# A transformer block with routed experts on one core: peaks issued from ScalarE's queue, GpSimd's order and the filling iterations rearranged

## The chip, the cores and the metric

The kernel runs on one core of a Trainium2 chip. The metric is the device time of one execution in microseconds, as the median of three runs. Engines: PE is TensorE, DVE VectorE, ACT ScalarE, POOL GpSimd, SP SyncE; each runs its own list of instructions in order, and semaphores order them against each other.

## What is computed

Thirty-two independent batches of 256 tokens with 128 features go through an attention part and an expert part, cut here to what matters:

```python
h = layernorm(x) * (1 + ca) + sa
std_logits = einsum('bhqd,bhkd->bhqk', q, k) * scale            # 16 heads of 8
write_lines, read_lines = exterior(w1, w2), exterior(r1, r2)    # 6 normalised cross terms a head
incidence = einsum('bqhp,bkhp->bhqk', read_lines, J_write)
bias = incidence * decays ** diffs_pos * past * bias_scale
attn = softmax(where(causal, -inf, std_logits + bias))
x = x + ga * (attn @ v @ w_out.T + b_out)
h = layernorm(x) * (1 + cb) + sb
x = x + gb * sum(e: ((silu(h @ W1[e]) * (h @ W2[e])) @ W3[e]) * weight[e])   # top 2 of 8 experts
```

## The kernel before, in words

Three stages follow each other: `setup` turns the weights, `attend` runs attention and routing over the batches and scatters each token's row to its two experts, `experts` works off 136 tiles of rows. The change touches `attend` alone.

`attend` is a software pipeline written out by hand. Every engine runs the same `iterations`: bodies for b = -4 to 3 written out, a loop whose body holds two iterations (b = 4 to 27), and bodies for b = 28 to 35 written out. An iteration has eight steps, p = 0 to 7, one for each pair of heads of batch b. In a step PE makes the scores of a pair (L632 to L634, into `sc`), DVE adds the weighted incidences to them (L795), ACT takes the exponential (L1039, `PT<-sc`), and PE uses `PT` for the values. `sc` has one buffer for a pair, so a step's scores wait for the exponential of the step before: score, addition, exponential and score form a ring. I call the eight exponentials E0 to E7.

Around the ring each iteration does parts of other batches, at fixed steps (the table `JOBS` for PE, `if p == ...` elsewhere):

- batch b+4: first layer norm (`first_stats` on DVE in step 2, `inverse_std` on POOL in step 6, `normalise` on ACT in step 7).
- batch b+3: its transposition `norm` and `hT`, the line projections `lines`, their cross products on POOL (`crosses`, L1223 to L1234, step 2), their lengths (ACT, L1087 to L1092, step 5), a Newton step and `line_tok` on POOL (`line_values`, L1241 to L1251, step 5). Keys and queries (`kq`) come to `dim_val`. Since PE multiplies bf16, every value is split in three bf16 parts: for the dims, ACT converts (L1082, step 3), POOL subtracts (`dim_rest`, L1146, step 5), ACT converts (L1095, step 6), POOL subtracts (L1153, step 7).
- batch b+2: the same split of the lines: POOL `decayed` (L1259, step 0), ACT L1067 (step 0), POOL L1132 (step 1), ACT L1072 (step 2), POOL L1137 (step 3). SP stores dims and lines to `kq_rows` in DRAM and loads them back as rows into `KT`, `QF` and `QI`, 960 KB for each half of the heads.
- batch b+1: `prescores`, scores without the bias (L645 to L647, into `pre`), whose row maxima DVE takes (L807); `prescore` gives which pair in which step: pairs 0 to 6 of batch b+1 in steps 1 to 7, pair 7 of batch b in step 0. POOL splits the maxima in three parts (`split_peaks`, half 1 of batch b in step 1, half 0 of batch b+1 in step 5), PE transposes them (jobs `max1`, step 2, and `max0`, step 6), ACT negates them into `peakT` (L1011), SP copies `peakT` by DMA into three rows of the query tile (`load_peaks`, L587). The first scores of each half wait for that copy (`peak_loaded`, ahead of L632 in steps 0 and 4).
- batches b-1 to b-3: output projection, second layer norm (`inverse_std` on POOL in step 0, `normalise` on ACT in step 1), routing, and four scatters on POOL (L1210), one in each of steps 4 to 7.

SP's body is the order of its queue:

```python
load_rows(b + 1, 1 - par, 1)
load_peaks(b, par, 1)
store_lines(b + 2, par)
load_peaks(b + 1, 1 - par, 0)
load_rows(b + 2, par, 0)
store_dims(b + 3, 1 - par)
```

Iterations b = -4 to -1 have no ring; they fill the pipeline.

Of the kernel before, what the change touches and what calls it, by code (L numbers as in the profile page):

```python
# [9 lines left out]
ALU = mybir.AluOpType  # L10
# [97 lines left out]

def prescore(b, p):

    return (b, p + 7) if p < 1 else (b + 1, p - 1)
# [303 lines left out]
def attend(nc, whole, stack, sb, sem, signal, v):  # L415
# [6 lines left out]
    with stack.enter_context(ExitStack()):  # L422
# [63 lines left out]
            sem(n) for n in ("sp_settled", "dve_settled", "pool_settled", "act_settled", "pe_settled", "init"))  # L486
        stats, var, rstd, shift, normed = signal("stats", 2), signal("var"), signal("rstd"), signal("shift"), signal("normed")
# [34 lines left out]

        def diagonal(bank_pair, n):

            return bank_pair[:, n, :].rearrange("p (t k) -> p t k", t=2)[:, :, 0:P]
# [9 lines left out]
        with nc.Block() as block:  # L535
            @block.sync
            def _(sp):
# [5 lines left out]
                def slots(par, kq, rows):  # L543

                    if rows == "raw":
                        return kq_rows[par][kq, RAW0:TOP].rearrange("(s r) h t -> (r h) s t", s=NS)
                    main = kq_rows[par][kq, 0:RAW0].rearrange("(s r) h t -> r h s t", s=NS)
                    main = main[0:DH] if rows == "dims" else main[DH:NM]
                    return main.rearrange("r h s t -> (r h) s t")

# [5 lines left out]

                def store_dims(jb, par):

                    hold(dim_low, jb)
                    for kq in range(2):  # L560
                        spread(slots(par, kq, "dims"), dim_part[:, :, kq], kq, dims_stored.sem)

                def store_lines(jb, par):

                    hold(line_low, jb)
                    for kq in range(2):
                        half = slice(kq * P, kq * P + P)
                        spread(slots(par, kq, "raw"), line_part[:, :, kq * T:(kq + 1) * T], kq, lines_stored.sem)
                        spread(slots(par, kq, "decayed")[:, :, half], line_part[:, :, 2 * T + kq * P:2 * T + (kq + 1) * P], kq, lines_stored.sem)

# [13 lines left out]
                def load_peaks(jb, par, half):  # L584

                    hold(used[f"max{half}"], jb)
                    sp.dma_start(QF[par][TOP:TOP + 3, 8 * half:8 * half + 8, :], peakT[half][:]).then_inc(peak_loaded[half].sem, 16)  # L587

                def body(b, par):
                    if live(b + 1):  # L590
                        load_rows(b + 1, 1 - par, 1)
                    if live(b):
                        load_peaks(b, par, 1)
                    if live(b + 2):
                        store_lines(b + 2, par)
                    if live(b + 1):
                        load_peaks(b + 1, 1 - par, 0)
                    if live(b + 2):
                        load_rows(b + 2, par, 0)
                    if live(b + 3):  # L600
                        store_dims(b + 3, 1 - par)
# [11 lines left out]
            def _(pe):  # L613
# [137 lines left out]
                def body(b, par):  # L751
                    for p in range(8):
# [33 lines left out]
            def _(dve):  # L786
                def body(b, par):
                    for p in range(8):
# [10 lines left out]
                        if p == 7 and live(b) and live(b + 1):  # L799
                            weigh(b + 1, 0)  # L800
                        pb, pp = prescore(b, p)
                        if live(pb):
# [7 lines left out]
                            if pp % 4 == 3:  # L810
                                wait(dve, maxed, pb, 4 * half + 4)
                                nc.vector.reduce_max(peak[half][:, :, 3], peak[half][:, :, 1:3], AX.X).then_inc(peaked.sem, 1)
                        extras(b, par, p)

                def bank_copies(b, p):

                    if p == 3 and live(b - 3):
# [5 lines left out]
                          .then_inc(used["rank"].sem, 1)  # L823
                def weigh(b, p):
# [158 lines left out]
            def _(act):  # L983
                def evacuate(name, jb, par):
# [63 lines left out]
                def body(b, par):  # L1048
                    for p in range(8):
# [8 lines left out]
                        if p == 4 and live(b):  # L1058
                            heads_out(b, 0)
                        small = [(name, off) for slot, _, name, off, bk in JOBS if slot == p and live(b + off)]  # L1060
# [7 lines left out]
                        if p == 1 and live(b - 2):  # L1068
                            normalise(b - 2, shift2, rs2, nb2, xhat2, ready["norm2"], normed2)
                        if p == 2 and live(b + 2):  # L1070
                            wait(act, line_rested, b + 2)
                            nc.scalar.activation(line_part[:, 1, :], line_rest[:], ACT.Copy).then_inc(line_mid.sem, 1)  # L1072
# [20 lines left out]
                        if p == 6 and live(b + 3):  # L1093
                            wait(act, dim_rested, b + 3)
                            nc.scalar.activation(dim_part[:, 1], dim_rest[:], ACT.Copy).then_inc(dim_mid.sem, 1)  # L1095
                        if p == 7 and live(b + 4):
                            normalise(b + 4, shift, rs1, nb1, xhat, ready["norm"], normed)

# [22 lines left out]
            def _(pool):  # L1121
                def body(b, par):
                    for p in range(8):
                        if p == 0 and live(b + 2):
                            decayed(b + 2)
# [4 lines left out]
                        if p == 1 and live(b + 2):  # L1130
                            wait(pool, line_high, b + 2)
                            nc.gpsimd.tensor_tensor(line_rest[:], line_val[:], line_part[:, 0, :], ALU.subtract).then_inc(line_rested.sem, 1)  # L1132
                        if p == 2 and live(b + 3):
                            crosses(b + 3)
# [418 lines left out]
```

## Time and profile before

| | us |
|---|---|
| median of 3 runs | 1282.61 (1281.86 to 1282.81) |
| profiled execution, its own time | 1280.0 |
| its span | 1278.2 |
| busy in the span: PE | 1007.1 (79%) |
| DVE | 915.7 (72%) |
| POOL | 847.1 (66%) |
| ACT | 730.3 (57%) |
| TensorE clock granted, mean | 0.959 |

The span begins with the first instruction and ends with the last; what the execution took beside it is 1.8 us. Busy time is the time in which an engine worked on an instruction; a share of the whole span mixes stages with different limits, so the stages have to be read apart. The first exponential of batch 0 starts at 96.99 us, the last of batch 31 at 941.52; the experts follow.

### The profile page before, as it was taken

How to read it: one execution, taken by the hardware profiler on the slowest of the kernel's cores; microseconds unless marked ns; L12 is line 12 of the kernel's file. 1: busy time of each engine (PE TensorE's matmuls, PEld its weight loads, DVE VectorE, ACT ScalarE, POOL GpSimd, SP SyncE). 2: the span in 40 equal slices, each digit the busy share in tenths (PEclk: the TensorE clock that was granted, in tenths of full speed). 3: DMA queues.
4: the chain of work that ended last, by engine and by line, in shares of the span. 5: the costliest groups of instructions: out<-in, count | busy, mean ns of one | idle time of the engine just before them, and what ended most of it. 6: DMA issues, size and time to landing. Idle time of an engine off the chain costs nothing. (4 is left out here: it accounts for less than half of the span.)

```text
span 1278.2 us, 33824 instructions
## 1 busy us (share of the span) xinstructions
PE 1007.1 (79%) x9409; PEld 781.5 (61%) x9410; DVE 915.7 (72%) x2382; ACT 730.3 (57%) x1612; POOL 847.1 (66%) x1493
## 2 busy tenths in 40 slices
PE   2358898888888888888888888888860988888867
PEld 1236676666666666666666666666640777777753
DVE  6028898888888787888887888889844455555436
ACT  2336777666666676666766666676442444444430
POOL 6666678888778787787887778786332455555540
PEclk9999999999999998999999999999975999999998
DMA  9056555555546554545555446555314222222229
GB/s 281 25 150 174 149 136 157 154 154 138 138 124 164 144 153 123 153 132 148 158 147 142 133 127 169 142 148 156 77 34 126 64 75 73 73 74 74 66 68 365
DMA packets 205990, 169.09 MB, mean 132 GB/s; under 512 B 56945, under 2 KB 183409, under 8 KB 205809
## 3 DMA queue, kind: packets, MB, share of 16 engines
q1 hardware_dynamic: 194400, 143.21, 42.1%
q0 software_dynamic: 8704, 18.04, 4.7%
q10 hardware_dynamic: 2832, 7.20, 1.5%
q8 instruction: 25, 0.41, 0.1%
q14 instruction: 29, 0.23, 0.1%
HBM read 90.81 MB, written 76.78 MB: 131 GB/s over the span
## 5 line engine op out<-in xcount | busy, mean ns | idle before, releaser
L807 DVE TENSOR_REDUCE peak<-pre 128x6 f32<-128x768 f32 x256 | 243.2, 950 | 83.3 <-PE pre L647 83.1
L1039 ACT ACTIVATE PT<-sc 128x768 f32<-128x768 f32 x256 | 206.6, 807 | 159.9 <-DVE sc L795 156.7
L1528 POOL DMA_INDIRECT yab<-y_out,xt x136 | 130.1, 957 | 137.5 <-DVE y_out L1474 100.3
L632 PE MATMUL sc<-queries,KT 128*128 128x256 bf16 x512 | 143.3, 280 | 95.3 <-DMA queries<-peakT 46.1
L795 DVE TENSOR_TENSOR sc<-sc,tt 128x512 f32<-128x512 f32 x256 | 176.9, 691 | 42.7 <-PE sc L634 37.5
L828 DVE TENSOR_TENSOR tt<-inc,decay 128x512 f32<-128x512 f32 x256 | 173.9, 679 | 0.3 <-PE inc L621 0.3
L1210 POOL DMA_INDIRECT xg<-stage,slot_i x128 | 133.9, 1046 | 58.5 <-issue 39.8
L647 PE MATMUL pre<-causal,identb 128*128 128x256 bf16 x512 | 142.7, 279 | 0.0
L634 PE MATMUL sc<-identb,causal 128*128 128x256 bf16 x512 | 141.9, 277 | 0.0
L646 PE MATMUL pre<-KT,queries 120*128 120x256 bf16 x512 | 141.7, 277 | 0.0
L632 PEld LDWEIGHTS sc<-queries,KT 128*128 128x128 bf16 x512 | 50.1, 98 | 143.9 <-ACT PT L1039 71.5
L645 PE MATMUL pre<-KT,queries 120*128 120x128 bf16 x512 | 115.2, 225 | 17.3 <-DMA QI<-kq_rows 11.2
L633 PE MATMUL sc<-queries,KT 128*128 128x128 bf16 x512 | 113.5, 222 | 0.0
L1438 ACT ACTIVATE silu<-up 128x256 f32<-128x256 f32 x136 | 52.3, 384 | 107.0 <-PE up L1374 91.0
L1481 DVE TENSOR_TENSOR hid<-silu,up 128x256 f32<-128x256 f32 x136 | 57.2, 421 | 77.5 <-ACT silu L1438 49.9
L621 PE MATMUL inc<-QI,KT 128*128 128x128 bf16 x1024 | 101.3, 223 | 0.0
L1390 PE MATMUL y<-w,hidT 128*128 x544 | 86.4, 282 | 12.7 <-ACT hidT L1448 10.3
L1223 POOL TENSOR_TENSOR outer<-lines 128x256 f32<-128x256 f32 x128 | 88.8, 726 | 7.6 <-ACT lines L1003 7.6
L661 PE MATMUL pv<-PT,VP 128*32 128x256 f32 x1024 | 87.4, 405 | 1.3 <-ACT PT L1039 1.3
L1390 PEld LDWEIGHTS y<-w,hidT 128*128 128x128 f32 x544 | 72.0, 193 | 18.2 <-issue 18.2
L621 PEld LDWEIGHTS inc<-QI,KT 128*128 128x128 bf16 x1024 | 80.5, 100 | 3.4
L1474 DVE TENSOR_SCALAR y_out<-y,xt 128x128 f32<-128x128 f32 x136 | 47.1, 346 | 41.2 <-PE y L1390 27.7
(263 smaller groups left out, 2809.6 us busy)
## 6 DMA issues: line engine op xcount, KB each, us to landing
KT<-kq_rows SPq DMA_DIRECT2D x64, 480.0 KB
queries<-kq_rows SPq DMA_DIRECT2D x64, 336.0 KB
kq_rows<-dim_part SPq DMA_DIRECT2D x64, 192.0 KB, 2.2
kq_rows<-line_part SPq DMA_DIRECT2D x64, 144.0 KB
QI<-kq_rows SPq DMA_DIRECT2D x64, 144.0 KB
xt<-xg SPq DMA_DIRECT2D x136, 65.0 KB
kq_rows<-dim_part SPq DMA_DIRECT2D x64, 128.0 KB, 2.1
kq_rows<-line_part SPq DMA_DIRECT2D x64, 96.0 KB
```

Source lines behind the costliest of these rows:

```text
L621: last = nc.tensor.matmul(inc[:, n, t, :], KT[par][:, h, blk], QI[par][:, h, blk], start=True, stop=True)
L632: nc.tensor.matmul(sc[:, n, 0:T], KT[par][:, h, 0:P], QF[par][:, h, :], start=True, stop=False)
L634: last = nc.tensor.matmul(diagonal(sc, n), causal[:], identb[:].unsqueeze(1).broadcast_to([P, 2, P]), start=False, stop=True)
L646: nc.tensor.matmul(pre[:, n, P:3 * P], QF[par][0:TOP, h, P:T], KT[par][0:TOP, h, :], start=False, stop=False)
L647: last = nc.tensor.matmul(diagonal(pre, n), identb[:], causal[:].unsqueeze(1).broadcast_to([P, 2, P]), start=False, stop=True)
L795: nc.vector.tensor_tensor(diag, diag, tt[p % 2][:], ALU.add).then_inc(added.sem, 1)
L807: nc.vector.reduce_max(peak[half][:, i:i + 2, 0:3], pre[:, :, 0:3 * P].rearrange("p n (g k) -> p n g k", g=3), AX.X)\
L828: nc.vector.tensor_tensor(tt[p % 2][:], inc[:], decay[:, 2 * p:2 * p + 2, :].unsqueeze(2).broadcast_to([P, 2, NT, P]), ALU.mult).then_inc( ...
L1039: nc.scalar.activation(PT[p % 4][:], sc[:, :, 0:3 * P], ACT.Exp).then_inc(exped.sem, 1)
L1210: nc.gpsimd.indirect_dma_start(xg[0:E * CAP, :], bass.IndirectOffsetOnAxis(slot_i[:, t, k:k + 1], 0), stage[par][:, t, k, :], None).then_i ...
L1390: last = nc.tensor.matmul(y[r % 2][:, 0:D], hidT[r % 2][:, m * P:(m + 1) * P], w3[:, span(e, 1), m, :].rearrange("p e d -> p (e d)"), star ...
L1528: nc.gpsimd.indirect_dma_start(yab, bass.IndirectOffsetOnAxis(xt[r][:, D:D + 1].bitcast(i32), 0), y_out[r % 8][:], None).then_inc(y_sent[r ...
```

## The change

- **Peaks.** `load_peaks` on SP goes away; ACT issues the same copy right behind `peakT`, after waiting for that evacuation (steps 2 and 6).
- **SP's body** becomes `load_rows(b + 1, half 1)`, `store_dims(b + 2)`, `store_lines(b + 2)`, `load_rows(b + 2, half 0)`: the dims are stored in the next body.
- **POOL's order.** `split_peaks(b, 1)` comes ahead of the second norm's `inverse_std`, which moves from step 0 to step 1; the last dims split moves from step 7 to step 1 of the next iteration; the dims' remainder moves behind the first norm's `inverse_std` in step 6; the four scatters now stand in steps 4, 5, 6 and 6.
- **ACT's order.** The second conversion of the dims moves from step 6 to step 7, the second norm's `normalise` from step 1 to step 2.
- **Filling iterations** (b < 0). The cross products, Newton steps and splits run on DVE instead of POOL (`fill`), the second line conversion one step earlier.
- **First pre-scores.** In iteration -1 all eight pairs of batch 0 are done, in steps 0 to 7 and ahead of PE's other jobs of a step; iteration 0 has none in step 0.

Its core as a diff:

```diff
+def first_ahead(b):
+
+    return isinstance(b, int) and b == -1
+
+
 def prescore(b, p):
 
+    if first_ahead(b):
+        return b + 1, p
+    if isinstance(b, int) and b == 0 and p < 1:
+        return NB, p
     return (b, p + 7) if p < 1 else (b + 1, p - 1)
...
                 def body(b, par):
                     if live(b + 1):
                         load_rows(b + 1, 1 - par, 1)
-                    if live(b):
-                        load_peaks(b, par, 1)
                     if live(b + 2):
+                        store_dims(b + 2, par)
                         store_lines(b + 2, par)
-                    if live(b + 1):
-                        load_peaks(b + 1, 1 - par, 0)
-                    if live(b + 2):
                         load_rows(b + 2, par, 0)
-                    if live(b + 3):
-                        store_dims(b + 3, 1 - par)
...
+                        pb, pp = prescore(b, p)
+                        if first_ahead(b):
+                            prescores(pb, 1 - par, pp)
                         jobs(b, par, p, 0)
-                        pb, pp = prescore(b, p)
-                        if live(pb):
+                        if live(pb) and not first_ahead(b):
                             prescores(pb, par if p < 1 else 1 - par, pp)
...
+                def fill(b, p):
+
+                    if p == 0 and live(b + 2):
+                        decayed(dve, nc.vector, b + 2)
+                        dim_last(dve, nc.vector, b + 2)
+                    if p == 1 and live(b + 2):
+                        line_remainder(dve, nc.vector, b + 2)
+                        line_last(dve, nc.vector, b + 2)
+                    if p == 3 and live(b + 3):
+                        crosses(dve, nc.vector, b + 3)
+                    if p == 5 and live(b + 3):
+                        line_values(dve, nc.vector, b + 3)
+                        dim_remainder(dve, nc.vector, b + 3)
...
                         nc.scalar.activation(peakT[half][:], B[0:24, 0:T], ACT.Copy, scale=-1.0).then_inc(done, 1)
+                        wait(act, used[name], jb)
+                        settle(act, act_settled)
+                        act.dma_start(QF[par][TOP:TOP + 3, 8 * half:8 * half + 8, :], peakT[half][:])\
+                           .then_inc(peak_loaded[half].sem, 16)
...
-                        if p == 1 and live(b - 2):
+                        if p == 2 and live(b + 2) and not filling(b):
+                            line_second(b + 2)
+                        if p == 2 and live(b - 2):
                             normalise(b - 2, shift2, rs2, nb2, xhat2, ready["norm2"], normed2)
...
-                        if p == 6 and live(b + 3):
+                        if p == 7 and live(b + 3):
                             wait(act, dim_rested, b + 3)
...
-                        if p == 0 and live(b - 2):
-                            inverse_std(b - 2, var2, mv2, ve2, nm2, norm_step2, rs2, rstd2, nb2, shift2, normed2)
+                        if p == 0 and live(b + 2) and not filling(b):
+                            decayed(pool, nc.gpsimd, b + 2)
                         if p == 1 and live(b):
                             split_peaks(b, 1)
...
+                        if p == 1 and live(b + 2) and not filling(b):
+                            dim_last(pool, nc.gpsimd, b + 2)
+                        if p == 1 and live(b - 2):
+                            inverse_std(b - 2, var2, mv2, ve2, nm2, norm_step2, rs2, rstd2, nb2, shift2, normed2)
```

The functions `crosses`, `line_values`, `decayed`, `line_remainder`, `line_last`, `dim_remainder` and `dim_last` hold the statements that stood in POOL's body, with the engine as an argument.

On POOL, the end of an iteration of batch b (here the one ahead of the loop), from the line tokens to the last scatter; `line_tok`, `dim_rest` and `dim_part` belong to batch b+3, `ve`, `nm`, `rs` and `nb` to the first norm of batch b+4, `xg` is a scatter, `stage<-ids` numbers the rows of batch b-2. Before:

```order
L1251 TENSOR_TENSOR line_tok<-cross,newton 128x384
L1146 TENSOR_TENSOR dim_rest<-dim_val,dim_part 128x512
L1210 DMA xg<-stage,slot_i 66560x130
L1161 TENSOR_SCALAR ve<-mv 128x2
L1162 TENSOR_SCALAR nm<-mv 128x2
L1165 TENSOR_TENSOR rs<-ve,neg_half 128x2
L1167 TENSOR_TENSOR nb<-nm,rs 128x2
L1210 DMA xg<-stage,slot_i 66560x130
L1189 COPY stage<-ids 128x4
L1153 TENSOR_TENSOR dim_part<-dim_rest,dim_part 128x512
L1210 DMA xg<-stage,slot_i 66560x130
```

and now:

```order
L578 TENSOR_TENSOR line_tok<-cross,newton 128x384
L1316 DMA xg<-stage,slot_i 66560x130
L1267 TENSOR_SCALAR ve<-mv 128x2
L1268 TENSOR_SCALAR nm<-mv 128x2
L1271 TENSOR_TENSOR rs<-ve,neg_half 128x2
L1273 TENSOR_TENSOR nb<-nm,rs 128x2
L604 TENSOR_TENSOR dim_rest<-dim_val,dim_part 128x512
L1316 DMA xg<-stage,slot_i 66560x130
L1295 COPY stage<-ids 128x4
```

The dims' remainder moved behind a scatter and the inverse deviation; the last dims split left this place, and one scatter moved up ahead of the Newton step.

On ACT, steps 1 and 2 of the same iteration: `PT` is an exponential, `lines` an evacuation, `xhat` the second norm of batch b-2, `peakT` the evacuated maxima, `line_part` the second line conversion, `egap` a routing step. Before:

```order
L1039 ACTIVATE PT<-sc 128x768
L1003 ACTIVATE lines<-bank 128x512
L1105 ACTIVATE xhat<-x_all,nb,rs 128x128 x2
L1039 ACTIVATE PT<-sc 128x768
L1011 ACTIVATE peakT<-bank 24x256
L1072 ACTIVATE line_part<-line_rest 96x768
L1077 ACTIVATE egap<-top 128x1 x2
```

and now:

```order
L1137 ACTIVATE PT<-sc 128x768
L1097 ACTIVATE lines<-bank 128x512
L1137 ACTIVATE PT<-sc 128x768
L1105 ACTIVATE peakT<-bank 24x256
L1108 DMA queries<-peakT 3x8x256
L1201 ACTIVATE line_part<-line_rest 96x768
L1209 ACTIVATE xhat<-x_all,nb,rs 128x128 x2
L1176 ACTIVATE egap<-top 128x1 x2
```

The issue of the peaks and the normalisation came between E2 and the exponential that follows.

## Rows read from the trace of the kernel before

**Rows 1.** Busy by stretch: length, PE, PEld, DVE, ACT, POOL, PEclk, DMA, GB/s.

```profile
60.00:100.00 40.00, 20.97 (x113) 15.55 (x114) 13.40 (x25) 15.50 (x32) 25.09 (x48) 0.91 0.56 146
...
220.00:860.00 640.00, 547.31 (x5849) 422.48 (x5847) 540.25 (x1356) 437.85 (x870) 512.16 (x963) 0.98 0.54 146
...
482.00:484.00 2.00, 2.00 (x21) 1.03 (x22) 0.85 (x2) 1.71 (x3) 1.10 (x1) 0.50 0.75 202
```

**Rows 2.** Waits, 300 to 800 us: who, for whom: total, times, longest.

```profile
PE sc L632 <- DMA queries<-peakT: 28.7, 18, 2.3
```

**Rows 3.** Timeline of ACT, exponentials: start, duration, instruction [idle before it <-releaser].

```profile
194.52 0.81 ACT L1039 ACTIVATE PT<-sc 128x768 f32<-128x768 f32 x1
...
441.02 0.79 ACT L1039 ACTIVATE PT<-sc 128x768 f32<-128x768 f32 x1
...
447.81 0.81 ACT L1039 ACTIVATE PT<-sc 128x768 f32<-128x768 f32 x1 [0.38 <-DVE sc L795]
...
450.59 0.81 ACT L1039 ACTIVATE PT<-sc 128x768 f32<-128x768 f32 x1 [0.33 <-DVE sc L795]
...
457.92 0.81 ACT L1039 ACTIVATE PT<-sc 128x768 f32<-128x768 f32 x1 [0.64 <-DVE sc L795]
...
467.39 0.81 ACT L1039 ACTIVATE PT<-sc 128x768 f32<-128x768 f32 x1
...
487.51 0.81 ACT L1039 ACTIVATE PT<-sc 128x768 f32<-128x768 f32 x1 [0.89 <-DVE sc L795]
...
496.78 0.79 ACT L1039 ACTIVATE PT<-sc 128x768 f32<-128x768 f32 x1
...
849.64 0.79 ACT L1039 ACTIVATE PT<-sc 128x768 f32<-128x768 f32 x1
```

**Rows 4.** Timeline of SP's queue and PE: peaks, rows, waiting scores.

```profile
436.02 0.74 SPq L587 DMA_DIRECT2D queries<-peakT  x1
...
438.74 0.10 PEld L632 LDWEIGHTS sc<-queries,KT 128*128 128x128 bf16 x1 [0.60 <-DMA queries<-peakT]
...
452.88 0.27 PE L632 MATMUL sc<-queries,KT 128*128 128x256 bf16 x1 [1.06 <-DMA queries<-peakT]
...
473.08 0.35 SPq L580 DMA_DIRECT2D KT<-kq_rows  x1
...
475.12 0.77 SPq L587 DMA_DIRECT2D queries<-peakT  x1
...
480.30 0.37 PE L632 MATMUL sc<-queries,KT 128*128 128x256 bf16 x1 [2.34 <-DMA queries<-peakT]
```

**Rows 5.** Timeline of POOL, end of batch 13's iteration.

```profile
459.60 0.32 POOL L1241 TENSOR_TENSOR newton<-newton,norm_half 128x64 f32<-128x64 f32 x1 [1.30 <-ACT newton L1092]
...
462.13 1.15 POOL L1146 TENSOR_TENSOR dim_rest<-dim_val,dim_part 128x512 f32<-128x512 f32 x1
...
463.44 1.03 POOL L1210 DMA_INDIRECT xg<-stage,slot_i  x1 [0.17 <-issue]
...
464.55 0.23 POOL L1161 TENSOR_SCALAR ve<-mv 128x2 f32<-128x2 f32 x1
...
465.97 0.19 POOL L1167 TENSOR_TENSOR nb<-nm,rs 128x2 f32<-128x2 f32 x1
```

**Rows 6.** Timeline of ACT and DVE, steps 0 and 1 of batch 13.

```profile
444.64 0.84 ACT L1067 ACTIVATE line_part<-line_val 96x768 bf16<-96x768 f32 x1 [1.61 <-POOL line_val L1259]
...
445.49 0.96 DVE L807 TENSOR_REDUCE peak<-pre 128x6 f32<-128x768 f32 x1 [1.21 <-PE pre L647]
...
447.00 0.70 DVE L795 TENSOR_TENSOR sc<-sc,tt 128x512 f32<-128x512 f32 x1
```

**Rows 7.** Timeline of ACT, steps 1 to 3 of batch 13.

```profile
446.56 0.87 ACT L1105 ACTIVATE xhat<-x_all,nb,rs 128x128 f32 x2
...
448.51 0.36 ACT L1011 ACTIVATE peakT<-bank 24x256 bf16<-24x256 f32 x1
...
452.81 0.63 ACT L1082 ACTIVATE dim_part<-dim_val 128x512 bf16<-128x512 f32 x1
```

More of the change, by code:

```diff
@@ L521, in attend, with slots, crosses @@
             .rearrange("p k (t x) -> p k t x", t=NT)[:, :, :, 0:2 * triple]
+        def slots(par, kq, rows):
+            if rows == "raw":
+                return kq_rows[par][kq, RAW0:TOP].rearrange("(s r) h t -> (r h) s t", s=NS)
+            main = kq_rows[par][kq, 0:RAW0].rearrange("(s r) h t -> r h s t", s=NS)
+            main = main[0:DH] if rows == "dims" else main[DH:NM]
+            return main.rearrange("r h s t -> (r h) s t")
+        def crosses(eng, ops, jb):
+            wait(eng, used["lines"], jb)
+            wait(eng, crossed, jb - 1)
+            settle(eng, crosses_settled)
+            for n in range(2):
+                p1 = lines[:, n].rearrange("p t (i h) -> p t i h", h=H)
+                p2 = lines[:, 2 + n].rearrange("p t (j h) -> p t j h", h=H)
+                for t in range(NT):
+                    last = ops.tensor_tensor(
+                        outer[:, NT * n + t].rearrange("p (i j) h -> p i j h", i=PD),
+                        p1[:, t].unsqueeze(2).broadcast_to([P, PD, PD, H]), p2[:, t].unsqueeze(1).broadcast_to([P, PD, PD, H]),
+                        ALU.mult)
+            last.then_inc(outered.sem, 1)
+            wait(eng, outered, jb)
+            wait(eng, squares, jb - 1)
+            wait(eng, line_turn, jb - 1)
+            by_kind = outer[:].rearrange("p (k t) f h -> p k t f h", k=2)
+            ops.tensor_tensor(cross_first, by_kind[:, :, :, 1:4, :], by_kind[:, :, :, 4:13:4, :], ALU.subtract)
+            for r, (f0, f1) in enumerate(((11, 14), (13, 7), (6, 9))):
+                last = ops.tensor_tensor(cross_last[:, :, :, r, :], by_kind[:, :, :, f0, :], by_kind[:, :, :, f1, :], ALU.subtract)
+            last.then_inc(crossed.sem, 1)
@@ new lines, in decayed, with line_remainder @@
+        def decayed(eng, ops, jb):
+            wait(eng, used["lineT"], jb)
+            ops.tensor_tensor(
+                line_val[:, 2 * T:3 * T].rearrange("p (n k) -> p n k", n=2),
+                line_val[:, 0:2 * T].rearrange("p (n k) -> p n k", n=4)[:, 0:4:3, :],
+                v["line_decay"][:], ALU.mult).then_inc(line_decayed.sem, 1)
+        def line_remainder(eng, ops, jb):
+            wait(eng, line_high, jb)
+            ops.tensor_tensor(line_rest[:], line_val[:], line_part[:, 0, :], ALU.subtract).then_inc(line_rested.sem, 1)
@@ L523, in diagonal, with filling @@
+        def filling(b):
+            return isinstance(b, int) and b < 0
         def diagonal(bank_pair, n):
@@ L555, in spread @@
                         sp.dma_start(dst[:, s0:s0 + count], src).then_inc(done, 16)
[L557 to L561, printed above, removed]
                 def store_lines(jb, par):
@@ L569, in store_lines, with store_dims @@
                         spread(slots(par, kq, "decayed")[:, :, half], line_part[:, :, 2 * T + kq * P:2 * T + (kq + 1) * P], kq, lines_stored.sem)
+                def store_dims(jb, par):
+                    hold(dim_low, jb)
+                    for kq in range(2):
+                        spread(slots(par, kq, "dims"), dim_part[:, :, kq], kq, dims_stored.sem)
                 def load_rows(jb, par, half):
@@ L800, in body @@
                             weigh(b + 1, 0)
+                        if filling(b) and p < 2:
+                            fill(b, p)
                         pb, pp = prescore(b, p)
@@ L812, in body @@
                                 nc.vector.reduce_max(peak[half][:, :, 3], peak[half][:, :, 1:3], AX.X).then_inc(peaked.sem, 1)
+                        if filling(b) and p >= 2:
+                            fill(b, p)
                         extras(b, par, p)
@@ L1059, in body @@
                             heads_out(b, 0)
+                        if p == 1 and filling(b) and live(b + 2):
+                            line_second(b + 2)
                         small = [(name, off) for slot, _, name, off, bk in JOBS if slot == p and live(b + off)]
```

123 lines of the change are left out of this document (48 added, 75 removed).

## The prediction, made before any run of the changed kernel

> **What bounds the kernel now.** I read the busy time by stretch first. In the loop over batches three engines are almost equally full and none is at its limit: of 640 us PE works 547, DVE 540, GpSimd (POOL) 512, ACT 438 [rows 1]. So no engine alone sets the time; waits between them do. The rows of the waits name one that falls on PE, whose next scores need maxima that travel by DMA: 28.7 us in 18 times over 500 us [rows 2].
>
> Then I followed the eight exponentials of an iteration on ACT (E0 to E7), because each of them closes the ring score, bias, exponential. E0 of batch 4 starts at 194.52 and E0 of batch 28 at 849.64 [rows 3]: 24 loop iterations of 27.30 on average. They alternate. Batch 13 takes 467.39 - 441.02 = 26.37, batch 14 takes 29.39. The difference lies before E5: E0 to E5 is 16.90 in batch 13 and 20.12 in batch 14; E5 to the next E0 is 9.47 and 9.27.
>
> What happens there stands in the transfers [rows 4]. In batch 14 SP issues the KT rows of the next batch at 473.08 and the peaks at 475.12, behind them in the same queue; PE gets them only at 480.30 after 2.34 of waiting, 5.1 us after the issue. In batch 13 the wait is 1.06. Where no rows stand ahead (issue at 436.02, weights at 438.74) it takes 2.7. The long wait also costs clock: PE runs at 0.50 just after it [rows 1].
>
> **The change, part by part, in the loop.** Times are after E0 of an iteration, worked with batch 13's rows.
>
> *E0 to E2, no gain.* ACT now waits 1.61 for GpSimd's decayed values ahead of E1 [rows 6]. With the last split of the dims moved out of the way, GpSimd is there in time. But E2 does not come earlier: hT, which ACT evacuates ahead of that wait, the line matmuls and the pre-scores of the next batch follow one another, their reduction starts at 445.49 having waited 1.21 for PE, and the bias addition for E2 stands behind it at 447.00 on DVE [rows 6]. That chain does not hang on the decayed values; when their wait goes, this one is late next. E2 (447.81 [rows 3]) stays at +6.8.
>
> *E2 to E3, dearer.* E3 is at +9.57, with 0.33 of ACT's idle time before it [rows 3]. ACT now also issues the peaks (0.75 on SP [rows 4], and about 0.1 until the evacuation is done) and normalises for the second norm here (0.87 [rows 7]), moved from the step before. 9.57 + 0.85 + 0.87 - 0.33 = +10.96. What queues behind the issue on ACT is the second line split, this normalisation and E3. For the issue on ACT the loop has no row; it could cost nothing, if ACT's own work covers it, or twice SP's 0.75. I take SP's value, the same transfer on the other queue, and keep 0 to 1.5.
>
> *E3 to E5, the gain.* The peaks leave ACT at 6.8 + 0.70 (447.81 to 448.51) + 0.36 + 0.1 = +7.95 [rows 3, 7]. Nothing of the rows is ahead of them: their queue is ACT's, and SP, no longer held by peaks and by the dims store at the end of its body, sends both halves of the rows back to back before E0. Bounds for the way are 2.7 and 5.1 [rows 4]; I take about 3, near the free case, since the stores of the dims, now moving at that time, still share the transfer engines. They are there at +11. PE starts the scores when E3's exponential (0.81 [rows 3]) is done, at +11.8; in batch 13 that was 452.88, +11.86 [rows 4]. ACT's list behind E3 runs 2.85 (450.59 to 452.81 + 0.63 [rows 3, 7]) and gives E4 at +13.8 at the latest. From PE's start to E5 batch 13 takes 457.92 - 452.88 = 5.04; so E5 is at +16.85, in every iteration, against 16.90 and 20.12.
>
> *E5 to the next E0, a little dearer.* GpSimd starts the Newton step 1.68 after E5 and is free at 4.21, where the dims' remainder stood [rows 5]. Now a scatter takes that place (0.16 + 1.03), then the inverse deviation (464.55, right behind the scatter in the old order, to 466.16, 1.6), then the remainder (1.15): done at 5.4 + 1.65 + 1.15 = 8.2. The second dims conversion on ACT, now in step 7 ahead of the normalisation, waits for it: 0.63 (the first conversion's duration), then 0.87 for the normalisation, less the 0.1 by which an ACT instruction starts before the end of the one ahead (447.81 + 0.81 against 448.51) [rows 3, 7]. E0 follows 8.2 + 0.63 + 0.87 - 0.1 = 9.6, say 9.65, after E5, against 9.47 and 9.27. GpSimd itself has room: the split of maxima ahead of the inverse deviation frees PE nothing, as PE's transposition of the maxima stands at a fixed place behind the pre-scores.
>
> An iteration is 16.85 + 9.65 = 26.5 and all are alike: 24 x (27.30 - 26.5) = 19 us less.
>
> *Before and after the loop.* From 60 to 100 us GpSimd is busy 25.1 and DVE 13.4 of 40 [rows 1]. The change gives DVE the filling work of GpSimd. If DVE did it in half the time and all of it lay on the path, that is 12 us; but the ACT steps between stay, the rows of the first batch still have to arrive, and PE now holds its next transposition behind the first pre-scores. It could also lose some 6, if the eight reductions of about 0.96 [rows 6] queue behind the moved work. I take 3 less. The last four batches before the drain and the first four have the same peak wait and lose part of it: 2 less. The drain has the same work, the experts are untouched: 0.
>
> **Sum.** 19 + 3 + 2 = 24 us. The profiled execution took 1280.0 (span 1278.2), so it would take 1256; the median of the runs shown is 1282.61, 2.6 above it, which gives **1258 us**.
>
> **Rivals.** *Slower (17%).* The peaks may arrive as late as before, because the stores and rows of SP fill the same transfer engines. They then land at 7.95 + 5.1 = +13.05, PE waits 1.25 from +11.8, and ACT has paid its issue besides. With the clock as after 480.30 the loss grows: batch 14's E0 to E5 exceeds batch 13's by 3.22, of which the longer wait is 1.28, so up to 1.9 more. An iteration is 27.75 to 29.7, middle 28.5: 24 x 1.2 = 29 more, less 5 at the ends, about 1306. From a way of 3.85 PE waits at all; from 4.65 the iteration passes 27.3 and the kernel is slower than before. The 2.7 of the free case speaks against it, the 5.1 for it.
>
> This rival is also what a rule of the Trainium skill would make of the change: "DMA: Bandwidth & Descriptors", section "Issuing engines are not separate DMA queues", says that transfers from any issuing engine run on the same 16 DMA engines and interleave, and that issuing from several only saves sequencer time. By that rule alone the time would be this rival's, about 1306; rows 4, where 2.7 and 5.1 differ by what stood ahead in the one queue, bear it out only in part. The same page, section "Queues, rings and completion order", has each engine go round-robin between queue rows packet by packet, by which a small transfer in a row of its own passes the rows, and the sum stands; no run here has shown two hardware queues at once in the loop.
>
> *Level (13%).* The dims' remainder comes late: if GpSimd starts the Newton step some 0.8 later, because the split of maxima and a scatter now stand directly ahead of it, E5 to E0 becomes 10.45, an iteration 27.3, and the loop gives nothing; with a prologue that gains as little, about 1281. The near-equal load of the engines speaks for it; GpSimd's idle time before the Newton step in batch 13, 1.30 [rows 5], against it.
>
> *More (12%).* The issue costs ACT nothing, E5 moves to about +16, an iteration to 25.65, and the prologue gains 8: 24 x 1.65 + 10 = 50 less, 1233. DVE's 540 of 640, 23.0 an iteration, leaves room for it. That the change does not do what it says is not open: the instructions stand where it puts them.
>
> **How the numbers follow.** The forecast has 58%; its own range, with the issue at 0 to 1.5 and the prologue at its bounds, is 1240 to 1274. About 0.2% (2.6 us) is what a measurement can tell from no change. Faster: 58 + 12 and 4 of the level case, 74%. Within: 7%. Slower: 17 and 2, 19%. To hold 8 in 10 the range takes the forecast, the level case and the better half of "more": 1232 to 1285.
>
> **What would show it.** Right: no alternation between odd and even E0s, about 26.5 each; PE's wait for the peaks nearly gone and the clock at full in the loop; E3 near +11 with a queue instruction on ACT ahead of it; ACT waiting for the dims' remainder in step 7. Wrong: a peak wait at E4 in every iteration (way over 3.85), GpSimd without idle time before the Newton step, or E0 in the first batch no earlier than before.

## The result: 1338.07 us, slower

The changed kernel took 1338.07 us (median of 10 runs, 1324.86 to 1352.82) against 1282.60 before (10 runs, 1279.93 to 1284.79): a ratio of 1.0421, 95% interval 1.0386 to 1.0456. The prediction was 1258. The profiled execution of the changed kernel took 1325.16 us, span 1323.0. Ratios, here and below, leave out runs that are over 1.5% longer than the fastest of the same kernel (two of these ten; kernel 11's profiled run is another, so that it has no row in the table of the experiments).

The first look is at the stretches. Columns as in [rows 1]; the loop's stretch answers to the second row there.

```profile
60.00:100.00 40.00, 19.23 (x102) 13.89 (x103) 20.50 (x44) 12.47 (x27) 5.23 (x14) 0.75 0.62 161
220.00:860.00 640.00, 528.79 (x5577) 408.74 (x5577) 516.35 (x1298) 413.60 (x827) 485.70 (x917) 0.96 0.53 139
374.00:375.00 1.00, 1.00 (x12) 0.52 (x14) 1.00 (x2) 0.19 (x1) 0.00 (x0) 0.50 0.88 205
```

All engines do less in the same 640 us than before. So it is a wait. The waits of the changed kernel, 300 to 800 us (total, times, longest), name it:

```profile
PEld sc L706 <- DMA queries<-peakT: 43.4, 17, 5.1
PE sc L706 <- DMA queries<-peakT: 39.5, 11, 4.8
```

PE still waits for the peaks, more seldom than in [rows 2] but longer: up to 4.8 us at a time in place of 2.3. The exponentials say where. These are the E0s of batches 4, 9, 10, 11, 12 and 28:

```profile
201.68 0.81 ACT L1137 ACTIVATE PT<-sc 128x768 f32<-128x768 f32 x1 [0.58 <-DVE sc L871]
...
343.17 0.81 ACT L1137 ACTIVATE PT<-sc 128x768 f32<-128x768 f32 x1 [2.55 <-DVE sc L871]
...
374.81 0.81 ACT L1137 ACTIVATE PT<-sc 128x768 f32<-128x768 f32 x1 [3.56 <-DVE sc L871]
...
403.26 0.81 ACT L1137 ACTIVATE PT<-sc 128x768 f32<-128x768 f32 x1 [0.73 <-DVE sc L871]
...
429.49 0.79 ACT L1137 ACTIVATE PT<-sc 128x768 f32<-128x768 f32 x1
...
885.36 0.81 ACT L1137 ACTIVATE PT<-sc 128x768 f32<-128x768 f32 x1 [0.83 <-DVE sc L871]
```

The loop takes (885.36 - 201.68) / 24 = 28.49 a batch (before 27.30 [rows 3]). Batch 11 takes 26.23, batch 9 takes 31.64. In the mean E0 to E5 fell from 17.93 to 17.28, and E5 to the next E0 rose from 9.36 to 11.20. Of the 44.8 us by which the span grew, 28.6 are the loop's, 7.2 lie ahead of batch 4's E0, 7.4 in batches 28 to 31, and 1.7 behind them.

The loss is the first half's peaks, those that the next batch's E0 needs. The queues and PE in batch 9, then in batch 11:

```profile
365.34 0.34 SPq L665 DMA_DIRECT2D KT<-kq_rows  x1
365.73 0.39 SPq L666 DMA_DIRECT2D queries<-kq_rows  x1
365.89 0.74 ACTq L1108 DMA_DIRECT2D queries<-peakT  x1
...
366.17 0.35 SPq L667 DMA_DIRECT2D QI<-kq_rows  x1
...
373.10 0.28 PE L706 MATMUL sc<-queries,KT 128*128 128x256 bf16 x1 [4.84 <-DMA queries<-peakT]
...
424.02 0.75 ACTq L1108 DMA_DIRECT2D queries<-peakT  x1
...
424.86 0.01 SPq L665 DMA_DIRECT2D KT<-kq_rows  x1
...
426.30 0.10 PEld L706 LDWEIGHTS sc<-queries,KT 128*128 128x128 bf16 x1 [0.17 <-DMA queries<-peakT]
```

In batch 9 SP issues rows 0.55 us ahead of the peaks, and the peaks need 7.2 us from their issue to the scores. I call this time the way. In batch 11 the peaks come 0.84 us ahead of the rows and need 2.3. So it is in all 24 loop batches: in the 11 in which SP issued KT rows first, E7 to the next E0 took 6.1 to 7.8; in the other 13, 4.1 to 5.2. TensorE pays again behind the long wait: its clock is at 0.50 of full speed at 374 us (window above), and E0 to E1 takes 4.5, against 2.6 in batches such as 12, where it stays at 1.00.

### The profile page after: what moved, and what is told of

Its sections match the earlier page's. It is cut to its first block and busy times, and to the rows that moved or that the text cites. A ratio compares the mean times of both kernels' runs of the same rounds, so it can differ in the third digit from the quotient of the medians.

```text
span 1323.0 us, 33800 instructions
## 1 busy us (share of the span) xinstructions
PE 1016.4 (77%) x9409; PEld 789.3 (60%) x9410; DVE 933.6 (71%) x2432; ACT 726.8 (55%) x1612; POOL 815.1 (62%) x1443
## 5 line engine op out<-in xcount | busy, mean ns | idle before, releaser
L1282 POOL CAST peak_part<-peak 128x16 bf16<-128x16 f32 x64 | 13.4, 210 | 148.2 <-DVE peak L890 145.3
L550 POOL TENSOR_TENSOR outer<-lines 128x256 f32<-128x256 f32 x116 | 80.6, 725 | 0.4 <-ACT lines L1097 0.4
```

## Experiments

All ratios are against the kernel before, with 95% intervals. Batch 0's E0, batch 4's and batch 28's come from the exponentials' rows, the loop is the difference of the last two divided by 24:

| kernel | E0 of 0 | of 4 | of 28 | loop | ratio |
|---|---|---|---|---|---|
| before | 96.99 | 194.52 | 849.64 | 27.30 | 1 |
| changed | 98.12 | 201.68 | 885.36 | 28.49 | 1.0421 |
| 1 rows behind the landing | 93.73 | 201.98 | 882.06 | 28.34 | 1.0339 |
| 2 second half's rows held | 93.82 | 203.71 | 876.36 | 28.03 | 1.0250 |
| 3 peaks on SP again | 94.32 | 200.90 | 851.18 | 27.10 | 0.9994 |
| 4 before, peaks on ACT | 97.58 | 210.11 | 891.03 | 28.37 | 1.0317 |
| 5 rows behind the issue | 94.12 | 195.02 | 844.72 | 27.07 | 1.0011 |
| 6 before, peaks on ACT, ordered | 95.64 | 193.67 | 846.51 | 27.20 | 1.0006 |
| 7 the same with the first batch's part | 91.88 | 188.60 | 842.29 | 27.24 | 0.9985 |
| 8 as 5, the wait last | 95.07 | 193.69 | 838.41 | 26.86 | 0.9931 |
| 9 ordered, all on SP | 93.81 | 191.84 | 836.62 | 26.87 | 0.9893 |
| 10 before, waits first | 96.71 | 195.38 | 852.49 | 27.38 | 0.9977 |
| 12 as 9, keys ahead | 94.26 | 202.03 | 891.55 | 28.73 | 1.0362 |

Theory A ahead of the first runs: the peaks share the transfer engines with rows that stood behind them before. B: ACT issues them late. C: POOL's new order costs.

### 1. Rows wait until the peaks have landed

```diff
                     if live(b + 2):
                         store_dims(b + 2, par)
                         store_lines(b + 2, par)
+                        if live(b + 1):
+                            hold(peak_loaded[0], b + 1)
                         load_rows(b + 2, par, 0)
```

> Edit: the changed kernel, and in SP's order the first half's key rows of batch b+2 are issued only when the first half's peaks of batch b+1 have landed (one wait more on SP; peaks still on ACT's queue). Theory A (the first half's peaks, now on another queue than the rows, share the transfer engines with rows that were held behind them before): the peak wait at E0 falls from 2.3 to 4.8 us to nothing, E7 to the next E0 comes back to 4.2 us in nearly every batch, and with the other steps left as they are the loop runs at its undisturbed 26.2 to 26.5 us: 24 x (28.5 - 26.5) = 48, and some 15 outside the loop: 1260 to 1290 us. Theory B (the peaks are late because ACT issues them late or slowly): nothing changes at E0, and rows that come later can only cost: 1335 to 1360. Theory C (the loss is in the new order of POOL, not in the transfers): 1330 to 1345.

1327.22 us, ratio 1.0339 (1.0287 to 1.0391). A miss in time, yet E7 to the next E0 is 4.0 in every loop batch, as A said. The loss moved: E1 to E2 rose to 5.84 in the mean. The rows come 3.0 us behind the peaks' issue, and the pre-scores of E1 wait for them (timeline, then the waits of the loop):

```profile
481.69 0.74 ACTq L1110 DMA_DIRECT2D queries<-peakT  x1
...
484.69 0.34 SPq L665 DMA_DIRECT2D KT<-kq_rows  x1
...
492.00 0.29 PE L721 MATMUL pre<-KT,queries 120*128 120x128 bf16 x1 [1.58 <-DMA QI<-kq_rows]
```

```profile
PE pre L721 <- DMA QI<-kq_rows: 41.3, 24, 2.2
```

B and C fall: with ACT and POOL unchanged the wait at E0 is gone.

### 2. Only the second half's rows held

```diff
                     if live(b + 1):
+                        if live(b):
+                            hold(peak_loaded[0], b)
                         load_rows(b + 1, 1 - par, 1)
```

> Edit: the changed kernel, and in SP's order only the second half's key rows are held until the first half's peaks of the batch ahead of them have landed; the first half's rows stay free. It tells which rows the peaks meet. Theory A with both halves in the way (the second half's rows are issued some 1.9 us behind the peaks and still ahead of their landing): part of the wait goes, 1300 to 1325 us. Theory A with the first half's rows alone in the way (issued within 0.6 us of the peaks): no change, 1330 to 1345. Theories B and C: 1330 to 1345 as well, so that this run tells only between the two forms of A.

1317.30 us, 1.0250 (1.0190 to 1.0311), which is the range of both halves in the way. The trace gives the second half a small part of it: the mean way of the first half's peaks in the loop falls from 4.7 to 4.2 us only. E7 to the next E0 stays long in the batches in which the first half's KT rows are issued ahead of the peaks (5.6 to 7.4) and is 4.1 to 4.9 in the others, so the first half's rows matter most.

### 3. Undo one part: peaks from SP again

```diff
-                        wait(act, used[name], jb)
-                        settle(act, act_settled)
-                        act.dma_start(QF[par][TOP:TOP + 3, 8 * half:8 * half + 8, :], peakT[half][:])\
-                           .then_inc(peak_loaded[half].sem, 16)
...
                     if live(b + 1):
                         load_rows(b + 1, 1 - par, 1)
+                    if live(b):
+                        load_peaks(b, par, 1)
                     if live(b + 2):
                         store_dims(b + 2, par)
                         store_lines(b + 2, par)
+                    if live(b + 1):
+                        load_peaks(b + 1, 1 - par, 0)
+                    if live(b + 2):
                         load_rows(b + 2, par, 0)
```

> Edit: the changed kernel with the peaks issued from SP again, at the places of SP's order where they stood before; POOL's order, ACT's remainders and the first batch's pre-scores stay as changed. Theory A: the first half's peaks are ahead of the rows again, the wait at E0 is gone; the second half's peaks stand behind rows and stores again, so that the wait at E4 of 1.3 to 3 us a batch comes back: 1265 to 1295 us. Theory B says the same, since the peaks leave ACT. Theory C: 1325 to 1345, since POOL's order stays.

1286.30 us, 0.9994 (0.9972 to 1.0017): with the peaks back in SP's order the whole loss is gone, and the rest of the change is worth nothing here. E3 to E4 is 4.17, but not for the peaks. The dims' stores now stand behind them in SP's order, and ACT waits for those stores at E3. That wait is not what E4 ends on, though: in the batch shown DVE's addition for E4 (L881) stands behind the routing of an older batch and ends after ACT is free, and kernel 9 below, without the wait, has 4.22.

```profile
481.15 0.76 SPq L672 DMA_DIRECT2D queries<-peakT  x1
482.11 3.06 SPq L640 DMA_DIRECT2D kq_rows<-dim_part  x6
...
486.39 0.63 ACT L1187 ACTIVATE dim_part<-dim_val 128x512 bf16<-128x512 f32 x1 [1.52 <-DMA kq_rows<-dim_part]
...
486.51 0.70 DVE L881 TENSOR_TENSOR sc<-sc,tt 128x512 f32<-128x512 f32 x1
...
487.25 0.81 ACT L1143 ACTIVATE PT<-sc 128x768 f32<-128x768 f32 x1 [0.23 <-DVE sc L881]
```

### 4. One part alone: the kernel before, peaks on ACT

```diff
-                        load_peaks(b, par, 1)
...
-                        load_peaks(b + 1, 1 - par, 0)
...
+                        act.dma_start(QF[par][TOP:TOP + 3, 8 * half:8 * half + 8, :], peakT[half][:])\
+                           .then_inc(peak_loaded[half].sem, 16)
```

> Edit: the kernel before, with the peaks alone moved to ACT's queue; SP's order is otherwise as before. Theory A: it loses at E0 as the changed kernel does (mean of about 2 us a batch, 48 us, and more where the clock falls) and gains at E4 about 1.3 us a batch: 1295 to 1335 us. Theory C: without POOL's new order nothing is lost and the wait at E4 goes: 1250 to 1275 us. Theory B: as A, 1295 to 1335, so that A and B are told apart by the first run.

1330.63 us, 1.0317 (1.0275 to 1.0359): this part alone makes most of the loss. Here SP issues rows ahead of the peaks in all 24 loop batches, and E7 to the next E0 is 4.3 to 5.9 in all of them (before 3.32 in the mean).

### What the transfers show

The packets of the three queues in batch 9 of the changed kernel, up to 370 us and in the 2 us after it (queue: packets, MB, share of 16 engines; q1 is SP's, q10 ACT's, q0 POOL's):

```profile
q1 hardware_dynamic: 205, 0.78, 76.3%
q0 software_dynamic: 4, 0.01, 0.8%
...
q1 hardware_dynamic: 128, 0.41, 79.6%
q0 software_dynamic: 30, 0.07, 17.6%
q10 hardware_dynamic: 27, 0.01, 4.1%
```

The peaks' queue moved nothing in the first of these stretches, 4.1 us, while 0.78 MB of rows that SP had issued went by; then all its 27 packets, the first at 370.39, 4.5 us after the issue. POOL's scatter issued at 366.02 went mostly with them. In the first run, with nothing ahead (481.69), the 27 packets moved from 483.1 on.

The loop's 24 batches show where the line lies: at the end of an issue, not at its start. An issue of KT rows takes SP 0.33, one of the peaks takes ACT 0.75 (batch 14 of the changed kernel):

```profile
512.59 0.75 ACTq L1108 DMA_DIRECT2D queries<-peakT  x1
512.70 0.33 SPq L665 DMA_DIRECT2D KT<-kq_rows  x1
```

In 16 batches KT's issue ended first, and the peaks' first packet moved 2.8 to 4.7 us after the start of their issue. Five of these, batch 14 among them, are of the 13 above: KT began 0.07 to 0.41 us behind the peaks. In the other eight KT's issue ended at least 0.04 us later, and the first packet moved after 1.4 us in every one. Kernel 2's trace has the same line, with 14 late and ten at 1.4. I call this theory D: what counts is the order of issue, on whichever queue. The next runs test it.

### 5. Rows wait until the peaks have been issued

```diff
                         act.dma_start(QF[par][TOP:TOP + 3, 8 * half:8 * half + 8, :], peakT[half][:])\
                            .then_inc(peak_loaded[half].sem, 16)
+                        if half == 0:
+                            act.sem_inc(peak_sent.sem, 1)
...
+                        if live(b + 1):
+                            hold(peak_sent, b + 1)
                         load_rows(b + 2, par, 0)
```

> Edit: the changed kernel; ACT counts up a semaphore when it has issued the first half's peaks of batch b+1, and SP issues the first half's rows of batch b+2 only after that (not after the landing, as the first run had it). Theory D (from the first four runs): the transfers of the two queues are served in the order of their issue, whichever queue they are on, so that the peaks wait for 0.8 to 1.0 MB exactly in those batches in which SP's rows are issued ahead of them (E7 to the next E0 of 5.4 to 7.8 us there, 4.1 to 4.5 where the peaks come first). Then every batch takes the 26.2 us of the undisturbed ones, with the rows some 0.4 us later than there at the most: 24 x 2.0 to 2.3 = 50 us less than the changed kernel, 7 less behind the loop and 4 ahead of it: 1255 to 1275 us. Theory A (the transfers share the engines, whatever the order): rows that follow the peaks by 0.8 us still slow them: 1295 to 1330. Theory E (rows that are issued later come too late for their own pre-scores, as in the first run, where E1 to E2 took 5.2 to 6.8 us): 1285 to 1310.

1283.97 us, 1.0011 (0.9983 to 1.0040). The loss is gone by order alone, which A (1295 or more) did not expect; every E7 to the next E0 in the loop is 3.98 to 4.01. But it landed just under E's range, not in D's: the rows follow by 1.8 us, and the pre-scores wait for them.

```profile
486.65 0.74 ACTq L1111 DMA_DIRECT2D queries<-peakT  x1
...
488.42 0.34 SPq L666 DMA_DIRECT2D KT<-kq_rows  x1
...
496.83 0.23 PE L722 MATMUL pre<-KT,queries 120*128 120x128 bf16 x1 [1.46 <-DMA QI<-kq_rows]
```

### 6 and 7. The kernel before with ordered peaks on ACT, then with the first batch's part

```diff
+                        if live(b + 1):
+                            hold(peak_sent, b + 1)
                         load_rows(b + 2, par, 0)
```

This is added to kernel 4, with ACT's semaphore of kernel 5. Kernel 7 adds `first_ahead` and `fill` from the change.

> Edit: the kernel before, with the peaks on ACT's queue and SP's rows held until the first half's peaks have been issued; POOL's, ACT's and the first batch's work stay as before. Theory D: the wait at E0 is gone, E7 to the next E0 is 3.2 to 3.5 us as before, the second half's peaks are no longer behind rows and E3 to E4 takes 3.0 us in place of 4.3 in the mean: a loop of 25.2 to 26.0 us, 24 x 1.3 to 2.1 = 31 to 50 us less than before: 1232 to 1255 us; and then POOL's new order is not needed for the gain. Theory C' (the moved peaks gain only together with POOL's new order): 1275 to 1290. Theory A: 1300 to 1330.

> Edit: the run before this one plus the part of the change that concerns the first batch (its pre-scores all in the iteration ahead of it, and VectorE in POOL's place in the filling iterations); POOL's, ACT's and SP's order in the loop are those of before, apart from the peaks. Theory: the first batch's E0 comes 3 us earlier (94 in place of 97 us, as in the first three runs) and nothing else differs from the run before it: 3 us less, with at most 2 us either way from the iterations after the filling. Rival (the filling is hidden by what the loop waits for): the same time to 0.1%.

1284.13 us, 1.0006 (0.9982 to 1.0030), and 1280.68 us, 0.9985 (0.9958 to 1.0012). Kernel 6 is a miss, and the most telling one: its time lies in the range of theory C', but at E4, where I had placed the gain, PE waits for the peaks as before, not for POOL.

```profile
471.89 0.35 SPq L581 DMA_DIRECT2D KT<-kq_rows  x1
...
474.00 0.73 ACTq L1008 DMA_DIRECT2D queries<-peakT  x1
...
478.95 0.37 PE L626 MATMUL sc<-queries,KT 128*128 128x256 bf16 x1 [2.12 <-DMA queries<-peakT]
```

Issue to scores 4.95 us, with 2.12 of waiting: on a queue of their own the peaks behind the KT rows fare as in [rows 4] (5.18 and 2.34). The change gains at E4 by its order of stores: it sends the second half's KT rows 9.9 to 16.9 us ahead of these peaks in the loop, where kernel 6 has 1.6 to 2.7. Kernel 7's first E0 is 3.8 us earlier than kernel 6's, its time 3.5 less, which the intervals don't separate.

### 8. As 5, with the wait taken last

```diff
                     hold(pre_ready, jb - 1, 4 * half + 1)
+                    if behind:
+                        hold(peak_sent, jb - 1)
                     done = rows_loaded[half].sem
```

> Edit: as the fifth run (peaks on ACT's queue, the rows issued after them), but SP waits for the peaks last, behind the four other waits that stand ahead of the rows, so that the rows follow the peaks' issue by some 0.9 us in place of 1.8. Theory F (in order of issue, what counts is how soon the first half's rows follow the first half's peaks: the pre-scores at E1 end their wait on those rows, E1 to E2 4.6 us at +1.8 and 3.4 to 3.7 at +0.5): E1 to E2 falls by 0.8 us, the loop from 26.9 to 26.2 to 26.5 us a batch: 10 to 17 us less than the fifth run: 1265 to 1275 us. Rival (something else than the rows sets E2 by now, so that the time goes to the step behind it): 1280 to 1288.

1275.79 us, 0.9931 (0.9906 to 0.9956): faster than both kernels, if by 0.7% only than the one before, and 0.8 us above theory F's range. The rows follow by 0.9 us, E1 to E2 is 4.22 (4.66 in kernel 5), the clock is full through the loop:

```profile
220.00:860.00 640.00, 552.63 (x5935) 423.59 (x5934) 559.78 (x1381) 437.19 (x885) 518.98 (x979) 1.00 0.57 147
```

The loop is 26.86, though, not the 26.2 to 26.5 expected: of the pre-scores' waits for rows in the loop, 18.8 us in kernel 5, 9.2 are left.

### 9. The same order, all on SP's queue

```diff
                     if live(b + 2):
                         store_dims(b + 2, par)
+                    if live(b):
+                        load_peaks(b, par, 1)
...
                     hold(pre_ready, jb - 1, 4 * half + 1)
+                    if peaks:
+                        load_peaks(jb - 1, 1 - par, 0)
```

The rest as in kernel 3.

> Edit: all of the change except the queue: the peaks are issued from SP as in the third run, but now the dimensions' stores stand ahead of the second half's peaks (in the third run they stood behind them, and ACT waited 1.5 us for them at E3), and SP takes the waits for the first half's rows ahead of the first half's peaks, so that the rows follow those by 0.8 us. Theory F: of the third run's 27.1 us a batch, E3 to E4 falls from 4.2 to some 3 us and E1 to E2 from 4.6 to 3.7: 25.2 to 26.2 us: 1238 to 1262 us, and faster than with the peaks on ACT's queue, whose issue costs 1 us at E2 to E3 (3.85 against 2.85). Theory G (a queue of their own is worth something to the peaks beside the order): 1262 to 1280, no better than the run before this one.

1274.88 us, 0.9893 (0.9842 to 0.9944), the lowest ratio, though its interval overlaps kernel 8's. F's size missed, and the time lies in G's range; but the loop, 26.87 against kernel 8's 26.86, speaks for neither: the queue makes no difference to it, either way. ACT no longer pays for the issue (E2 to E3 2.85 against 3.90), and E3 to E4 gives the same back (4.22 against 3.23). DVE's list shows why: the routing of an older batch stands ahead of the bias addition for E4 (L884), though PE's scores for it begin at 499.36.

```profile
498.85 0.94 DVE L898 TENSOR_REDUCE peak<-pre 128x6 f32<-128x768 f32 x1
...
499.71 1.38 DVE L990 TENSOR_TENSOR slot_pick<-hot,slot_at 128x32 f32<-128x32 f32 x1
...
501.84 0.70 DVE L884 TENSOR_TENSOR sc<-sc,tt 128x512 f32<-128x512 f32 x1
```

### 10. The kernel before, rows 1 us closer behind the peaks

```diff
-                        load_peaks(b + 1, 1 - par, 0)
...
                     hold(pre_ready, jb - 1, 4 * half + 1)
+                    if peaks:
+                        load_peaks(jb - 1, 1 - par, 0)
```

> Edit: the kernel before, with one thing altered: SP takes the waits for the first half's rows ahead of the first half's peaks, so that rows follow peaks by 0.8 us in place of 1.8. Theory F: the pre-scores of the next batch get their rows 1 us earlier, E0 to E2 falls from 6.6 to 5.8 us: up to 24 us less, and half of that if E3 to E4 gives it back: 1258 to 1272 us. Rival (E0 to E1 is set by something else than the rows in the kernel before): 1278 to 1288.

1282.12 us, 0.9977 (0.9953 to 1.0002): the rival. E0 to E1 stays at 4.27; in that kernel it does not hang on the rows.

### 11 and 12. Keys ahead of the peaks

```diff
                     done = rows_loaded[half].sem
                     sp.dma_start(KT[par][0:TOP, heads, :], kq_rows[par][0, :, heads, :]).then_inc(done, 16)
+                    if behind:
+                        hold(peak_sent, jb - 1)
```

Kernel 12 has `load_peaks` in the same place, in kernel 9.

> Edit: as the eighth run (peaks on ACT's queue), but of the first half's rows the keys (480 KB) are free to go ahead of the peaks, and the queries and their line rows (336 and 144 KB) wait until the peaks have been issued. By order of issue the peaks wait for 480 KB at most, some 2 us less than for 960, and the rows are complete sooner. Theory F (the cycle that binds is peaks, then 960 KB of rows, then the pre-scores at E1 that wait 0.2 to 0.8 us for them, then four steps to the next peaks): the wait at E1 goes, the loop falls from 26.9 to 26.2 to 26.5 us: 1258 to 1268 us. Rival (480 KB ahead is already too much for the peaks: E7 to the next E0 rises by 1 us or more and TensorE's clock falls behind it): 1285 to 1310.

> Edit: as the ninth run (everything on SP's queue), with the same order: keys of the first half, first half's peaks, queries. Theory F: 1252 to 1266 us, at or below the run before it. Rival (as there: the peaks late behind 480 KB): 1280 to 1305. If this run and the one before it agree within 0.5%, the queue itself is worth nothing and the order is all.

Kernel 11 took 1291.08 us (a median of 1286.9 in the runs that the ratio takes), 1.0018 (0.9981 to 1.0055), and kernel 12 1331.15 us, 1.0362 (1.0327 to 1.0397). Kernel 11 lies at the low end of its rival's range, kernel 12 above its rival's. Kernel 12 has one queue, KT ahead by 0.2 to 0.7 us in every loop batch, and is nearly as slow as the changed kernel:

```profile
482.50 0.36 ACT L1118 ACTIVATE peakT<-bank 24x256 bf16<-24x256 f32 x1
...
483.80 0.33 SPq L665 DMA_DIRECT2D KT<-kq_rows  x1
484.25 0.75 SPq L674 DMA_DIRECT2D queries<-peakT  x1
...
489.28 0.28 PE L719 MATMUL sc<-queries,KT 128*128 128x256 bf16 x1 [3.96 <-DMA queries<-peakT]
```

So 480 KB ahead are already too much: the mean way in the loop is 4.4 us, where kernel 9 has 2.3. Kernel 12 pays besides for its one list. The peaks stand there behind the keys and the keys' waits, and are issued 1.04 us after the end of their evacuation in the mean (here 1.39); in kernel 11 ACT issues them after 0.10, as in the changed kernel. So the two differ by more than the queue, and kernel 12's 3.4% over kernel 11 are no price of the queue. In kernel 11's trace the peaks' first packet is late (1.8 to 3.5 us) in 15 of the 24 batches and at 1.4 in nine. No run separates these shares.

## Why the prediction was wrong

- **E0 to E2, no gain: right.** 6.52 in batch 11, +6.8 forecast (7.10 in the loop's mean, where the lower clock behind the long waits is in it).
- **E2 to E3, dearer: right in size, of no weight.** 3.85 against 4.16 forecast, 2.78 before. Kernels 8 and 9 show that E4 does not come later for it.
- **E3 to E5, the gain: it came, for another reason than mine.** The wait at E4 did go (E0 to E5 16.49 in batch 11, 16.85 forecast, 17.28 in the loop's mean), by the order of the stores. The premise, "Nothing of the rows is ahead of them: their queue is ACT's", is false: a queue of their own is no way past rows issued earlier (kernel 6, and the packets).
- **E5 to the next E0, a little dearer: the step that failed.** Forecast 9.65, measured 11.20 in the loop's mean. Where the peaks come first it was right (9.74 in batch 11), but I costed only GpSimd's chain there and put the way of the first half's peaks at nothing, by the same premise. SP's one queue had kept these peaks ahead of the rows; taking them off it removed that order, and of this I had no term. In 11 of 24 loop batches E7 to E0 then takes 6.1 to 7.8 and in five more 4.4 to 5.2, against 4.1 to 4.2 in the other eight: most of the loop's loss, with the clock's behind it.
- **Before and after the loop: 5 us less forecast, 16 more measured.** With the peaks in order batch 0's E0 is at 94.12 and 95.07 (kernels 5 and 8), 96.99 before, so the 3 us ahead of it were there. In the changed kernel it is at 98.12: rows are ahead of its peaks too, which are issued at 89.87 and reach the scores at 96.10.
- **The rivals.** 'Slower' had the mechanism, transfers that fill the same engines, at 17%, but put it at E4 with a way of 5.1 and so 1306; it came at E0, with a way of up to 7.2. The dims' remainder ('level') was no bound: undisturbed E5 to E0 was as forecast.
- **The rules.** The Trainium skill, "DMA: Bandwidth & Descriptors", section "Issuing engines are not separate DMA queues", says that an issue from another engine saves sequencer time alone; the loops of kernels 8 and 9 agree (26.86 and 26.87). The round-robin by packet of its section "Queues, rings and completion order", on which I let the sum stand, did not let 27 packets past the 205 ahead of them. Whether those 27 already stood ready in their queue by then no run shows.

Shown: undoing the queue alone takes the loss away (3), the queue alone makes most of it (4: 1.0317 of 1.0421), the order alone removes it (5, 8), and without a second queue a wrong order brings a loss back (12, in part by a later issue). Open: by which part of the hardware the order is kept.

## What to carry to other kernels

A transfer moved to another engine's queue leaves the order that its old queue kept, and in these runs it went behind whatever rows were issued before it. Before such a move, list for every copy what may be issued just ahead of it and in how many batches, and hold a large load behind the small one's issue, not its landing (1.0339 behind the landing in kernel 1; 1.0011 and 0.9931 behind the issue in kernels 5 and 8). The queue's move itself gained nothing here that the order on one queue did not give as well (kernels 8 and 9).

## What the runs showed that I had not expected

- SP's and ACT's queues were served in about the order in which issues ended: 4.5 us without one of 27 small packets, with 0.78 MB of another queue going by in the first 4.1. One scatter on POOL's queue, in batch 9, waited as long.
- A single wait's place is worth 0.8% of the kernel: ahead of four other waits of SP the rows followed the peaks by 1.8 us, behind them by 0.9 (kernels 5 and 8).
